# Graph attention with residual norm: half of the edge loads issued by ScalarE, and a last group of two blocks

## What was changed

The edges of the second half's rows (h = 1) are issued by ScalarE on its own DMA queue, each five chunks ahead right after a mask; SyncE issues those of the first half, the nodes and the weights, and now also the first nodes, which ScalarE issued before. The segments have other sizes. The nodes of blocks 14 and 15 are loaded at the places 25 and 26 of the order, where they were at 21 and 22. The last group has two blocks where it had three, so the chunks run (14,0), (15,0), (14,1), (15,1) at the end. The rescale factor stands in the column of e ahead of its segment's weights and is made in the same GpSimd operation. ScalarE rescales the second half in the chunk before the one that opens the segment there. In the last rows, row tile 6 is normalised by VectorE, and the flag is read before the stores are waited for. The diff, cut to its core:

```diff
-SEG_BLOCKS = (1, 1, 2, 2, 2, 2, 3, 3)
+SEG_BLOCKS = (1, 1, 2, 3, 3, 2, 2, 2)
 SEGS = len(SEG_BLOCKS)
 SEG_START = tuple(sum(SEG_BLOCKS[:s]) for s in range(SEGS + 1))
-LAST_BLOCKS = 3
+LAST_BLOCKS = 2
...
+SECOND_OPENED = {AT[(SEG_START[s], 1)]: s for s in range(1, SEGS)}
...
-SOURCE_SLOT, BIAS_SLOT, SUM_SLOT, FOLD_SLOT, GUARD_SLOT = 6, 19, 9, 25, 27
-ROW_LOADS_AFTER = 15
+SOURCE_SLOT, BIAS_SLOT, FOLD_SLOT, TOTAL_SLOT, GUARD_SLOT = 6, 12, 26, 28, 29
+ADD_AT = (None,) + tuple(min(q + 8, 20) for q in range(1, 11)) + (20, 22, 23, 26, 26)
+ROW_LOADS_AFTER = 6
...
-def score_slot(q):
-
-
-    s = segment_of(q)
-    first, slots = AT[(SEG_START[s - 1], 0)], 2 * SEG_BLOCKS[s - 1]
-    return first + max(0, slots - 3 - (s == SEGS - 1) - (SEG_START[s + 1] - 1 - q))
-
-
-def top_slot(s):
-
-    return score_slot(SEG_START[s + 1] - 1)
-
-
-
-
-SPREAD_AT = (None, 1, 3, 6, 10, 14, 18, 23)
-SPREAD_BANK = (0, 0, 1, 4, 5, 6, 7, 2)
+
+
+SCORE_AT = (None, 0, 2, 2, 4, 4, 5, 9, 10, 11, 16, 17, 19, 20, 24, 25)
+LOAD_AT = SCORE_AT[:NB - 2] + (25, 26)
+
+
+
+
+SPREAD_AT = (None, 1, 3, 6, 12, 18, 21, 26)
+SPREAD_BANK = (0, 0, 1, 4, 5, 6, 3, 7)
 SPREADS = {n: s for s, n in enumerate(SPREAD_AT) if s}
 
-TOTAL_PIECES = ((6, 0, SIDE - E1), (7, SIDE - E1, 2 * (SIDE - E1)), (5, 2 * (SIDE - E1), D))
-SCORED_IN = {n: [q for q in range(1, NB) if score_slot(q) == n] for n in range(NCH)}
-TOP_STARTS = {top_slot(s): s for s in range(1, SEGS)}
+TOTAL_PIECES = ((4, 0, SIDE - E1), (5, SIDE - E1, 2 * (SIDE - E1)), (6, 2 * (SIDE - E1), D))
+SCORED_IN = {n: [q for q in range(1, NB) if SCORE_AT[q] == n] for n in range(NCH)}
+LOADED_AT = {n: [q for q in range(1, NB) if LOAD_AT[q] == n] for n in range(NCH)}
+TOP_STARTS = {SCORE_AT[SEG_START[s + 1] - 1]: s for s in range(1, SEGS)}
...
+        def e_cols(b):
+
+            first = b * JT + segment_of(b)
+            return slice(first, first + JT)
+
+        def rescale(s):
+            first = e_cols(SEG_START[s]).start - 1
+            return slice(first, first + 1)
...
-            return IT <= r < RT - 1
+            return IT <= r < RT - 2
...
             for k, (c0, c1) in enumerate(((0, WT_COLS[1]), (WT_COLS[1], WT_COLS[2]))):
                 sp.dma_start(att_WT[:, c0:c1], WT[:, c0:c1]).then_inc(wt_in[k], 16)
+            load_nodes(0)
             for n, (b, h) in enumerate(CHUNKS):
                 if n:
-                    for q in SCORED_IN[n]:
+                    for q in LOADED_AT[n]:
                         load_nodes(q)
+                if h:
+                    continue
                 if n == RAW:
                     sp.wait_ge(mask0_set, JT)
                 elif n > RAW:
@@ -330,7 +335,7 @@
                     for part in range(2):
                         at = slice(part * CW // 2, (part + 1) * CW // 2)
                         sp.dma_start(raw[:, 0, at], adjT[b, h, :, at]).then_inc(raw0_in[part], 16)
...
-                    for q in SCORED_IN[0]:
+                    for q in LOADED_AT[0]:
                         load_nodes(q)
                 else:
                     sp.dma_start(raw[:, n % RAW, :], adjT[b, h]).then_inc(raw_in[n % RAW], 16)
@@ -341,8 +346,9 @@
             store(sp, fast, RT - 2, RT - 1, stored)
             store(sp, fast, RT - 1, RT, stored)
             sp.wait_ge(flag_set, 1)
+            again = sp.value_load(flag[0:1, 0:1], min_val=0, max_val=1)
...
-                nc.gpsimd.tensor_tensor(rescale[:, s:s + 1], euler[:, 0:1], top_drop[:, s:s + 1], ALU.pow)\
-                  .then_inc(rescale_set, 1)
                 pool.wait_ge(above_set, s)
                 for b in range(SEG_START[s], SEG_START[s + 1]):
-                    of_block = slice(b * JT, (b + 1) * JT)
-                    nc.gpsimd.tensor_tensor(e[:, of_block], euler[:, :], above[:, of_block], ALU.pow).then_inc(e_set, 1)
+                    with_factor = b == SEG_START[s]
+                    cols = slice(e_cols(b).start - with_factor, e_cols(b).stop)
+                    nc.gpsimd.tensor_tensor(e[:, cols], euler[:, 0:JT + with_factor], above[:, cols], ALU.pow).then_inc(e_set, 1)
...
             def rescale_high(s):
 
-                act.wait_ge(rescale_set, s)
+                act.wait_ge(e_set, SEG_START[s] + 1)
                 act.wait_ge(mm_done, block_done(SEG_START[s] - 1))
+                if s == SEGS - 1:
+                    act.wait_ge(prior_set, len(TOTAL_PIECES))
                 for r in range(IT, RT):
-                    nc.scalar.activation(bank(r)[:, 0:E1], bank(r)[:, 0:E1], ACT.Copy, scale=rescale[:, s:s + 1])\
+                    nc.scalar.activation(bank(r)[:, 0:E1], bank(r)[:, 0:E1], ACT.Copy, scale=e[:, rescale(s)])\
...
-            act.dma_start(x_all[:, 0:JT, :], x_nodes[0].rearrange("p (t d) -> p t d", t=JT)).then_inc(x_in[0], 16)
+            def load_second(n):
+
+                b, h = CHUNKS[n]
+                if n == RAW:
+                    act.wait_ge(mask0_set, JT)
+                elif n > RAW:
+                    act.wait_ge(*mask_made(n - RAW))
+                act.dma_start(raw[:, n % RAW, :], adjT[b, h]).then_inc(raw_in[n % RAW], 16)
+
+            for n in range(1, RAW):
+                if CHUNKS[n][1]:
+                    act.wait_ge(x_in[0], 16)
+                    load_second(n)
             act.wait_ge(const_set, CONSTANTS)
             nc.scalar.activation(warm[:, :], step_bias[:, :], ACT.Exp)
             exponentials()
@@ -437,8 +457,10 @@
             for n, (b, h) in enumerate(CHUNKS):
                 if n:
                     to_mask(n)
-                if n in OPENED and b and b in SEG_START:
-                    rescale_high(segment_of(b))
+                if n + RAW < NCH and CHUNKS[n + RAW][1]:
+                    load_second(n + RAW)
+                if n + 1 in SECOND_OPENED:
+                    rescale_high(SECOND_OPENED[n + 1])
                 if n + 1 in OPENED:
                     high(OPENED[n + 1])
                 if n == NCH - 2:
@@ -446,10 +468,12 @@
                         transposed(act, fast, r)
             for r in range(2, RT):
                 transposed(act, fast, r)
-            for r in range(IT, RT - 1):
-                normalise_act(act, fast, r)
+            for r in range(IT, RT):
+                if on_act(r):
+                    normalise_act(act, fast, r)
             act.wait_ge(flag_set, 1)
-            with general_path(act, ahead, "general_act"):
+            again = act.value_load(flag[0:1, 0:1], min_val=0, max_val=1)
...
+                for q in range(1, NB):
+                    if ADD_AT[q] == n:
+                        add_block(q)
+                if n == FOLD_SLOT:
+                    fold()
+                if n == TOTAL_SLOT:
+                    keep_prior()
...
-            for r in range(IT):
+            for r in range(IT - 1):
                 end_of(dve, fast, r)
                 if r:
                     normalise_dve(dve, fast, r - 1)
@@ -655,17 +681,22 @@
                 sums(r)
                 reciprocal(dve, fast, r)
                 if r == IT:
+                    end_of(dve, fast, IT - 1)
+                    normalise_dve(dve, fast, IT - 2)
+                elif r == IT + 1:
                     normalise_dve(dve, fast, IT - 1)
-                if r >= IT + 2:
+                else:
                     end_of(dve, fast, r - 2)
             end_of(dve, fast, RT - 2)
             end_of(dve, fast, RT - 1)
+            normalise_dve(dve, fast, RT - 2)
             rows_held()
             normalise_dve(dve, fast, RT - 1)
             raise_flag()
 
             dve.wait_ge(flag_set, 1)
-            with general_path(dve, ahead, "general_dve"):
+            again = dve.value_load(flag[0:1, 0:1], min_val=0, max_val=1)
...
-                pe.wait_ge(rescaled[1], IT * (SEGS - 1))
+                pe.wait_ge(rescaled[1], IT * (SEGS - 2))
...
-                    if n >= NCH - LAST_BLOCKS and i == IT - 1 and not last_block:
-                        between_chunks(JT * (n - (NCH - LAST_BLOCKS)) + t)
+                    if n >= NCH - LAST_BLOCKS and i == IT - 1 and t < JT // (1 + last_block):
+                        between_steps(JT * (n - (NCH - LAST_BLOCKS)) + t)
                 if not last_block:
                     last.then_inc(mm_done, 1)
 
-            def between_chunks(step):
+            def between_steps(step):
 
                 if step == 0:
                     pe.wait_ge(consts_in, 16)
-                if 0 <= step - PROJECT_STEP < IT:
-                    project(pe, fast, step - PROJECT_STEP)
                 if 0 <= step - TRANSPOSE_STEP < IT:
                     transpose_sums(pe, fast, step - TRANSPOSE_STEP)
+                if 0 <= step - PROJECT_STEP < IT - 1:
+                    project(pe, fast, step - PROJECT_STEP)
 
             def between_tiles(i):
+
+                if i == 0:
+                    project(pe, fast, IT - 1)
                 if i >= 1:
```

(64 more changed lines are left out.)

## What the kernel has to compute

```python
H = X @ W_fc + b_fc                      # X is 8192 x 256
s_src = H @ w_att[:d]
s_dst = H @ w_att[d:]
scores = s_src[:, None] + s_dst[None, :] + b_att
scores = where(A > 0, scores, -1e9)      # A is 8192 x 8192, int32
alpha = softmax(scores, axis=1)
out = layernorm(X + alpha @ H, eps=1e-5)
```

## Baseline

| | before |
|---|---|
| median of 3 runs | 164.76 us (164.64 to 166.04) |
| the profiled execution's own time | 163.97 us |
| its span, slowest core (all cores) | 162.2 us (160.9 to 162.2) |
| TensorE busy, matmul (share of the span) | 140.5 us (87%) |
| VectorE, ScalarE, GpSimd busy | 115.0, 109.7, 33.5 us |
| edge products (L751) busy | 119.2 us |
| read from HBM | 42.60 MB |

### Its profile

One profiled execution on the slowest core, in us unless ns is written; L12 is line 12 of the kernel. 1 busy time (PEld: TensorE's weight loads), 2 busy tenths in 40 slices (PEclk: granted clock), 3 DMA queues, 4 the chain that ended last, 5 costly groups with the idle time before them and its releaser, 6 DMA issues.

```text
span 162.2 us, 3266 instructions; the slowest of 8 cores (160.9 to 162.2 us)
## 1 busy us (share of the span) xinstructions
PE 140.5 (87%) x1175; PEld 118.3 (73%) x1175; DVE 115.0 (71%) x404; ACT 109.7 (68%) x169; POOL 33.5 (21%) x58
## 2 busy tenths in 40 slices
PE   6397877959799989997998699999999999999920
PEld 5286765848588868885886588878888888887710
DVE  0247888292829596999799969999979664375760
ACT  3006749379967995999197949968899996700430
POOL 2000030140060008000700074000960000142260
PEclk9999997899999999999999999999999999999996
DMA  3899999999999999999999999999999940000323
GB/s 88 183 335 328 351 311 344 331 362 327 318 381 321 326 352 347 333 309 332 325 323 327 312 350 339 366 325 331 335 356 335 346 196 4 4 0 0 131 77 61
DMA packets 8082, 43.88 MB, mean 271 GB/s; under 512 B 896, under 2 KB 1408, under 8 KB 4096
## 3 DMA queue, kind: packets, MB, share of 16 engines
q1 hardware_dynamic: 7920, 43.13, 80.2%
q10 hardware_dynamic: 144, 0.52, 1.1%
HBM read 42.60 MB, written 1.05 MB: 269 GB/s over the span
## 4 chain that ended last, share of the span: by engine, by line
DMA 34%; PE 32%; ACT 12%; DVE 7%; issue 6%; POOL 3%; SPq 3%; ACTq 0%
DMA raw<-in_adjT 34%; PE banks L751 27%; ACT mask L429 8%; PE banks L241 3%; ACT G L412 2%; DVE G L520 2%; ACT banks L420 2%; DVE junk_dve L481 2%; SPq L316 1%; POOL rstd L271 1%; PE banks L226 1%; PE banks L737 1%; DVE y L251 1%; POOL e L380 1%; DVE stats L256 1%
## 5 line engine op out<-in xcount | busy, mean ns | idle before, releaser
L751 PE MATMUL banks<-G,mask 128*128 128x257 f16 x1024 | 119.2, 275 | 5.7 <-ACT mask L429 4.5
L751 PEld LDWEIGHTS banks<-G,mask 128*128 128x128 f16 x1024 | 99.6, 98 | 22.7 <-issue 6.1
L429 ACT ACTIVATE mask<-raw,step_bias 128x1024 f16<-128x1024 int32 x62 | 67.2, 1143 | 3.9 <-DMA raw<-in_adjT 3.7
L412 ACT ACTIVATE G<-x_all,e 128x256 f16<-128x256 f32 x64 | 27.2, 501 | 15.4 <-issue 8.8
L520 DVE SCALAR_TENSOR_TENSOR G<-x_all,e,G 128x256 f16<-128x256 f32 x64 | 26.7, 480 | 7.2 <-ACT G L412 7.2
L375 POOL TENSOR_TENSOR rescale<-euler,top_drop 128x1 f32<-128x1 f32 x7 | 6.5, 924 | 93.2 <-DVE top_drop L504 93.2
L481 DVE CUSTOM_DVE_ANT_0 junk_dve<-x_all,wd 128x256 bf16<-128x256 f32 x60 | 21.7, 422 | 0.0
L380 POOL TENSOR_TENSOR e<-euler,above 128x4 f32<-128x4 f32 x15 | 18.7, 1263 | 0.0
L528 DVE TENSOR_SCALAR banks<-banks,rescale 128x257 f32<-128x257 f32 x28 | 11.7, 485 | 8.8 <-PE banks L751 7.7
L547 DVE TENSOR_TENSOR xsum<-xsum,x_all 128x1024 f32<-128x1024 f32 x14 | 17.1, 1220 | 0.0
L420 ACT ACTIVATE banks<-banks,rescale 128x257 f32<-128x257 f32 x28 | 10.7, 438 | 1.6 <-PE banks L751 1.6
(11 more groups left out here) (65 smaller groups left out, 73.6 us busy)
## 6 DMA issues: line engine op xcount, KB each, us to landing
raw<-in_adjT SPq DMA_DIRECT2D x31, 1024.0 KB, 16.1
x_all<-in_x_nodes SPq DMA_DIRECT2D x15, 512.0 KB, 17.2
raw<-in_adjT SPq DMA_DIRECT2D x2, 512.0 KB, 9.0
x_all<-in_x_nodes ACTq DMA_DIRECT2D x1, 512.0 KB, 5.3
out<-y SPq DMA_DIRECT2D x1, 512.0 KB, 2.8
row_consts<-in_W_b SPq DMA_DIRECT2D x1, 384.5 KB, 14.8
out<-y SPq DMA_DIRECT2D x1, 256.0 KB, 3.9
out<-y SPq DMA_DIRECT2D x2, 128.0 KB, 2.8
```

Of the source, the lines that this page charges most:

```text
L412: nc.scalar.activation(g_slot(b)[:, t, 0, 0:D], x_all[:, j, :], ACT.Copy, scale=e[:, j:j + 1])\
L429: nc.scalar.activation(mask[:, n % MSK, at], raw[:, n % RAW, at], ACT.Sigmoid, bias=step_bias[:, 0:1], scale=200.0).then_inc(mask_set, 1)
L751: return nc.tensor.matmul(bank(h * IT + i)[:, 0:E1], mask[:, n % MSK, at:at + P], g_slot(b)[:, t, part, 0:E1], start=(b == 0 and t == 0 an ...
```

## Expected

Loads of 42.6 MB (DMA full until 131 us) and TensorE (edge products 119.2 us) set the pace; TensorE's lost time decides. Gains of 2.6 less losses of 1.0 give 1.6 us gained: 163.2 us, range 160.3 to 166.0.

## Timing with the edit

The kernel now needs 2.9% more time.

The change makes the kernel slower: 169.32 us (169.20 to 171.29, five runs) against 164.76 us, a ratio of 1.029 with a 95% interval of 1.026 to 1.033. The profiled execution took 171.29 us, its slowest core 169.5 us, the others 165.5 to 169.1 us. TensorE is busy for as long as before (141.1 us against 140.5), and it waits longer: for masks 10.9 us where it was 6.2 us before (medians of the eight cores; 12.8 and 4.5 us on the slowest, whose 4.5 us are the least of all cores before).

The account below looks back on a forecast made before the run.

Parts of the forecast that it names:

- Early edge chunks share the transfer engines: Start of the loads: early edge chunks share transfer engines; 0.4 us lost, together with first nodes queueing behind weights on SyncE.
- ScalarE's 16 issues: ScalarE now issues 16 loads at 0.53 us each, 8 us more, mostly hidden; 0.6 us charged as loss.
- The strongest way to the other side: Neighbouring chunks delivered together, ScalarE's issues late, mask waits double by 4.5 us: 167.5 us; slower by over 1%: 0.20.
- Gains of 2.6 us: Sum of the gains forecast: 0.9 last group, 0.8 masks, 0.5 factor, 0.4 end, before 1.0 us of losses.
- The gap before the last group: TensorE's wait while ScalarE rescales four banks ahead of the block's weights; rescaling the second half later gains 0.9 us.
- The end of the rows: At the end one 0.27 us shift leaves the chain and the flag is read before stores land; together 0.4 us gained.
- 0.8 us less waiting for masks: TensorE's 4.5 us of mask waits: node loads four chunks later let masks arrive earlier; 0.8 us gained.
- The factor made in one operation: Factor joins the weights in one GpSimd operation, shortening chains behind maxima; 0.5 of 4.8 us gained.
- First nodes behind the weights on SyncE: At the start, first nodes queue behind weights on SyncE; part of a 0.4 us loss shared with early edge chunks.

## Review

### Why the prediction was wrong

The prediction was 163.2 us; measured were 169.32 us. The forecast of faster failed, and so did the range, which ended at 166.0 us. The main cause of the measured outcome is the second DMA queue: with all edge loads put back on SyncE and everything else left as changed, the kernel took 0.994 of the time before, and with the change 1.029; on one chip that was 164.00 us against 170.04 us. By the traces, what it cost came about because the second queue's chunks landed ahead of chunks needed earlier. The parts of the forecast, one by one:

- **Early edge chunks share the transfer engines: 0.4 us, together with the move of the first nodes. This is the step that failed.** It was mis-sized by more than ten times: 5.6 us, the difference between the change and a kernel with one queue whose ScalarE was kept busy with a copy in the place of each issue. The trace shows the size. From 8 to 29 us ScalarE's queue had 47.4% of the engines' time and SyncE's 52.1%. Chunks 3 and 5 came in ahead of chunk 2, 2.1 MB that at 331 GB/s take 6.3 us, and mask 2, made from chunk 2's edges, came 6.1 us later than with one queue (29.4 against 23.3 us). The DMA engines lost nothing: on core 1 they moved 336 GB/s against 337 from 10 to 120 us, and the last edges of all landed at 134.3 us, with one queue at 135.3 us (medians of the cores). They moved the right bytes in the wrong order. The Trainium skill, page "DMA: Bandwidth & Descriptors", section "Queues, rings and completion order", says that each DMA engine takes turns between the queues it has work for, a packet at a time. By that rule, the trace agrees: about half the time went to the queue whose chunks could wait. Its section "Issuing engines are not separate DMA queues" adds that issuing from several engines at once saves only the issue time. The two rates above, 336 and 337 GB/s, agree.
- **Why the lateness stays.** In the kernel before, TensorE's edge products alone were busy for 119 of the 137 us from the first to the last, so there is little idle time to catch up in. With the second queue put into the old kernel, 6.1 of the 6.3 us were still there at the last product; in the change 5.0 of 6.1 us (157.0 less 152.0). With the second queue used only from chunk 7 on, chunk 2 was on time, chunk 10 landed after chunk 11 (62.8 and 58.4 us) and was 5.3 us late in TensorE, and the kernel was as slow (1.036).
- **A small part of the loss is the clock.** After its 8.16 us of waiting TensorE worked on chunk 2 for 4.97 us rather than 3.72, at a granted clock of 0.74. With one queue most cores had the same after a shorter wait, and in all the edge products were busy for 119.7 us in the change against 119.2 us with one queue on the same chip (medians of the cores), so this is about half a microsecond.
- **ScalarE's 16 issues: charged 0.6 us.** Nothing speaks against it: 0.47 us was measured with a copy in the place of each issue, which covered three quarters of what an issue takes, and that is hardly more than the noise. One issue took ScalarE 0.34 us; the forecast had counted with SyncE's 0.53 us.
- **The strongest way to the other side** was named rightly: chunks delivered together, the earlier one late, mask waits 4.5 us more, 167.5 us. By the medians of the cores mask waits rose by 4.7 us (6.2 to 10.9 us), so the size was right too; the slowest cores show 8.3 us (4.5 to 12.8), as the slowest core before had waited less than any other. The time was 1.8 us over the 167.5 us, which stood on the 163.2 us and so on gains that didn't come (and 163.2 and 4.5 make 167.7). With four node blocks ahead of chunk 2 on one queue and none on the other, this deserved to be the likeliest case and got one chance in five.
- **Gains of 2.6 us.** Without the second queue 0.9 us appeared (163.42 against 164.28 us), and 0.9 us again on another chip (164.00 against 164.94 us). The gap before the last group closed, as forecast, but TensorE's wait there had been only 0.31 us and not the 0.9 us put down for it. The end of the rows, put down with 0.4 us, was 0.7 us shorter: from the last product to the end of the span 9.6 us with one queue against 10.3 us before (medians of the cores). Of the 0.8 us less waiting for masks, put down to the later node loads, nothing came: with one queue those waits were 6.4 and 6.2 us on two chips, 6.2 us before. Chunk 8 began 2.0 us later than before (51.2 against 49.2 us), where the larger segments load nodes earlier, and chunk 22 began 1.7 us earlier (106.1 against 107.8 us).
- **The factor made in one operation: 0.5 us off the waits for maxima.** This was taken off the wrong wait. TensorE waits there for VectorE's part, which comes ahead of GpSimd's operation; with one queue those waits were 5.5 and 5.7 us on two chips, 4.8 us before (medians of the cores).
- **First nodes behind the weights on SyncE: part of the 0.4 us loss.** It was no loss. VectorE had the attention weights at 3.1 us rather than 6.4 us on the slowest cores, and the first product came at 13.2 us rather than 14.3. Chunk 2 didn't come earlier for it.

One thing stays open. A kernel with all real loads on one queue and 16 loads of 2 KB on the second took 1.027, though its chunk 2 was only 0.9 us late. There all edges landed later and later, the last at 138.4 us against 135.3 and 134.1 us with one queue alone, and the rate was 330 GB/s. In the change neither the rate nor the last landing shows such a cost, so little of the 5.6 us can be of that kind; why the small loads did it stays open. That the order is the mechanism is what the traces show (the share of the queues, later chunks landing first, the late chunk, its lateness kept to the end). No run kept the second queue's bytes and restored the order: issued three chunks ahead instead of five, the second queue made mask 2 late by less, 27.2 against 29.7 us, and the last product ended as late, on another chip.

### What to carry to other kernels

Here the DMA engines were full, and a second queue brought no byte sooner: the last edges landed at the same time. It gave away the order, and the consumer that needs the chunks in order waited for the queue with more in front of the next chunk. Before splitting loads over two queues, count what stands ahead of the next needed chunk on its own queue and what the other queue may bring before it that isn't needed yet; the second, divided by the measured rate, is an estimate of the lateness (here 6.3 us for 6.1 measured). And if the engine behind has little idle time, as here, most of that lateness is paid.

### What the runs showed of the hardware

- 16 loads of 2 KB on a second queue, 2,304 packets and 0.8% of the engines' time by the page, went with a kernel 2.7% slower than before where the same without them was 0.6% and 0.4% faster. They took 8.9 us each to land (median) while the other queue was full.
- A load issued by ScalarE right behind a mask held it up for 0.56 us (0.34 us for the issue itself), as it went out only when the mask was complete (31.07 us against a start of 28.85 and 2.19 us of work); an activation in the same place held it up for 0.42 us.
- While TensorE waited for mask 2 in the change, its granted clock was down at 0.50 from 28.0 to 31.3 us, which is 1.2 GHz. It was 0.74 from 31.4 to 36.4 us, with the products running, and 1.00 from 36.5 us. The 32 products of that chunk took 4.97 us, those of a chunk at full clock 3.72 us.
- All loads issued by ScalarE in one order cost 1.7% more than all issued by SyncE (1.011 against 0.994, on two chips).
